# Two steps of a fused convolution kernel: LN2's variance behind the activation's planes, the last attention product in bank 4, r1 in banks 5 and 6

## Chip, cores and metric

One Trainium2 chip, one core. The metric is the device time of one execution in microseconds (us); a smaller time is better.

## The reference

Input is x, 8 images of 32 channels and 32 x 32 pixels, float32. Two blocks follow each other.

- Block 0: layer norm over the last axis (LN1); q, k and v each by a 1x1 and a 3x3 convolution; channel attention in 8 heads of 4 channels (scores between channels, softmax, product with v); an output product `o_w`; sum with x (called x1 in the kernel). Then LN2, gate and info (each a 1x1 and a 3x3 convolution, 64 channels), gelu(gate) * info, a 1x1 convolution `r1`, and the sum with x1 (called x2).
- Block 1: a 3x3 convolution (`conv1`), instance norm, leaky relu; on its result a 3x3 convolution `conv2` and a mask (sigmoid of a 3x3 convolution); q, k and v by 1x1 convolutions of the masked activation; attention of each pixel over its 3x3 neighbours; `out1 * mask + (1 - mask) * out2`, and the sum with x2.

## The kernel before, in words

The images are worked on in four pairs (0 to 3). A tile has 128 partitions: 4 blocks of 8 image rows times 32 channels. Each engine runs a program of its own, written out by hand; `Signal` objects are semaphores that count the steps of a pair. Nothing is reordered: what stands behind a waiting instruction on its engine, or on the queue of SP, waits with it.

The loop has two steps, `step(0, True)` and `step(1, False)`. A step of pair p runs block 1 of pair p, the gate, info and `r1` of pair p+1, the attention front (q, k, v, scores, head softmax) of pair p+2 and, where `norm` is true, LN1 of pair p+3. A prologue runs ahead of them, and a tail follows with block 1 of pairs 2 and 3 and the gate and info of pair 3.

TensorE's order in a step (line 1580): `qk` of p+2, `conv1` of p with the two small averages for the instance norm, `gram`, `v_by_head`, `mask_conv`, `by_head`, `conv2`, `window_q`, then the nine taps of `gate_info(p+1)` dealt out between `window_k`, `window_scores`, `window_v`, `probs_transposed` and `window_out`, and last `reduce_1(p+1)`. `gate_info` waits for LN2's rows of p+1 at its first tap and for their edge rows, brought by DMA, at its fourth. `window_k` waits for the halo rows of `xm`, also brought by DMA.

VectorE's order (line 1219): x1 and the centred LN2 of p+1, the statistics and the normalised activation of p (`inorm` to `in_planes`), `head_scores` of p+2, the second half of LN2 (`ln_apply`), `scaled_act`, `masked` (which writes `xm`), `head_mix`, the window softmax, `gated`, and the x2 sum with its planes. The variance for LN2 is a sum on VectorE (`ln_var`, L942), and its power -1/2 is taken by GpSimd (`rstd`, L486).

GpSimd (line 542) takes `complement` (omm, L511, one minus mask), `residual`, `rstd`, the instance norm's `inorm_rstd` and `scaled_weights`, and `final` (L531, L535). ScalarE evacuates PSUM and computes the exponentials, gelu, and a part of the shifted planes.

The queue of SP (line 433) takes in a step: loads for later pairs, `ln2_edges(p+1)` (L403, L404, wait for LN2's rows), `halo(p)` (L409, L410, wait for `xm`), LN1's planes or `ln2_edges(p+2)`, and `store(p)`, which waits for `final`.

PSUM has 8 banks. Of those that matter: the gate and info of pairs 1 to 3 lie in banks 0 to 3, the front's scores in bank 3, q of the windows in bank 4 (later the second half of the transposed values), keys and scores of the windows in banks 5 and 6, the window output in bank 5. The attention product of pair 3 stood in bank 3 and that of pair 2 in bank 7; `r1` of pairs 1 and 2 stood in banks 1 and 6.

Of the kernel before, what the change touches and what calls it, by code (L numbers as in the profile page):

```python
# [34 lines left out]
PAIRS = B // 2  # L35
# [62 lines left out]
def build(nc, x, shape_consts, vectors, w1_qkv, w3_qkv, w1_gi, w3_gi, conv_w, l1_qkv, r1_t, out):  # L98
    with ExitStack() as ctx:
# [211 lines left out]

        def attn_bank(pair):

            return 7 if pair == PAIRS - 2 else 3

        def r1_banks(pair):
            return (0, 1) if pair in (0, PAIRS - 1) else (1, 6)

        def values_banks(early):

# [148 lines left out]
        def _(pool):  # L469
# [12 lines left out]
            def rstd(n, pair):  # L482

                g, rs = g_ln[n], g_rs[n]
                pool.wait_ge(g.sem, g.at(pair, 5))
                nc.gpsimd.tensor_tensor(ln_s[n][:, 3, :], ln_s[n][:, 2, :], neg_half[:, :], ALU.pow)\  # L486
                  .then_inc(rs.sem, 1)
# [7 lines left out]
            def scaled_weights(pair):  # L495

                pool.wait_ge(g_inr.sem, g_inr.done(pair))
                pool.wait_ge(g_c2.sem, g_c2.before(pair))
                for i in range(2):
                    by_channel = inorm_v[0:3 * C, I_RSTD, i:i + 1].broadcast_to([3 * C, 2 * 3 * C])  # L500
                    nc.gpsimd.tensor_tensor(w_in[:, i, :, :, :].rearrange("p k y o -> p (k y o)"),
                                            w_conv[:, 1:3, :, :].rearrange("p k y o -> p (k y o)"),
                                            by_channel, ALU.mult).then_inc(g_win.sem, 1)
# [34 lines left out]
            def in_planes_copied(pair):  # L538

                pool.wait_ge(planes_by["in"]["dve"].sem, planes_by["in"]["dve"].done(pair))  # L540

            def step(pair, norm):
                complement(pair)
                if norm:
                    rstd(0, pair + 3)
                residual(pair)
                if norm:
                    rstd(1, pair + 2)
                    inorm_rstd(pair + 1)
                    scaled_weights(pair + 1)  # L550
                    in_planes_copied(pair + 1)
                    final(pair, pair)
                else:
                    rstd(1, pair + 2)
                    final(pair, pair)
                    inorm_rstd(pair + 1)
                    scaled_weights(pair + 1)
# [25 lines left out]
            rstd(1, 0)  # L583
            rstd(0, 2)
            pool.wait_ge(s_diag, 16 * (1 + R + 2))
            rstd(1, 1)
            inorm_rstd(0)
            scaled_weights(0)
            step(0, True)
            step(PAIRS - 3, False)  # L590
            but_last, last = PAIRS - 2, PAIRS - 1
# [11 lines left out]
        def _(act):  # L603
# [55 lines left out]
            def gelu(pair, i):  # L659
                act.wait_ge(g_i.sem, g_i.done(pair))  # L660
                act.wait_ge(g_gi.sem, g_gi.before(pair))
                nc.scalar.activation(gate[:, 2 * i:2 * i + 2, :], gate_banks(pair, i)[:, :, 0:BLK], ACT.Gelu)\  # L662
                  .then_inc(g_gelu.sem, 1)
# [76 lines left out]
            def pv_evac(pair):  # L740
                act.wait_ge(g_pv.sem, g_pv.done(pair))
                act.wait_ge(g_fin.sem, g_fin.before(pair))
                nc.scalar.activation(pv[:, :], ps[:, 5, :], ACT.Identity, bias=vec[:, V_BV:V_BV + 1])\  # L743
                  .then_inc(g_pv_sb.sem, 1)
# [4 lines left out]
            def x2_planes(pair):  # L749
                planes("x2", x2[pair % 2], sh_x2, g_x2, g_c1, pair)  # L750
# [4 lines left out]
            def step(pair, norm):  # L755
                load_exp_table()
                squares(1, pair + 1)
                conv1_evac(pair)
                qk_t_evac(pair + 2, 0)
                qk_t_evac(pair + 2, 1)  # L760
                in_planes(pair)
                v4_evac(pair + 2)
                tanh_mask(pair)
                if norm:
                    squares(0, pair + 3)
                head_exp(pair + 2)
                q_evac(pair)
                k_evac(pair)
                out1_evac(pair)
                key_windows(pair)  # L770
                if not norm:
                    squares(1, pair + 2)
                window_exp(pair)
                v_evac(pair)
                load_gelu_table()
                probs_t(pair)
                gelu(pair + 1, 0)
                gelu(pair + 1, 1)
                x2_planes(pair + 1)
                pv_evac(pair)  # L780

            act.wait_ge(s_vec, 16)
            load_exp_table()
# [57 lines left out]
        def _(dve):  # L841
# [97 lines left out]
            def ln_var(n, pair):  # L939
                g, sq = g_ln[n], g_sq[n]  # L940
                dve.wait_ge(sq.sem, sq.done(pair))
                nc.vector.reduce_sum(ln_s[n][:, 1, :], ln_q[n][:, :, :], AX.X).then_inc(g.sem, 1)  # L942
                dve.wait_ge(g.sem, g.at(pair, 4))
                nc.vector.tensor_scalar(ln_s[n][:, 2, :], ln_s[n][:, 1, :], 1.0 / W, EPS, ALU.mult, ALU.add)\  # L944
                  .then_inc(g.sem, 1)
# [195 lines left out]
            def in_planes(pair):  # L1141
                planes("in", act_c, sh_in, g_lr, g_c2, pair)
# [75 lines left out]

            def step(pair, norm):
                ln2_center(pair + 1)  # L1220
                ln_var(1, pair + 1)
                inorm(pair)
                inorm_mean(pair)
                center(pair)
                lrelu(pair)
                variance(pair)
                in_planes(pair)
                head_scores(pair + 2)
                ln_apply(1, pair + 1)
                scaled_act(pair)  # L1230
                if norm:
                    ln1_center(pair + 3)
                head_max(pair + 2)
                masked(pair)
                if norm:
                    ln_var(0, pair + 3)
                head_mix(pair + 2)
                if norm:
                    ln_apply(0, pair + 3)
                    ln1_neighbours(pair + 3)  # L1240
                else:
                    ln2_center(pair + 2)
                window_softmax(pair)
                if not norm:
                    ln_var(1, pair + 2)
                window_probs(pair)
                if norm:
                    planes("ln1", ln1_out, sh_ln1, g_ln[0], g_v4, pair + 3)
                    gated(pair + 1, 0)
                    gated(pair + 1, 1)  # L1250
                else:
                    ln_apply(1, pair + 2)
                    gated(pair + 1, 0)
                    gated(pair + 1, 1)
                x2_all(pair + 1)
# [70 lines left out]
        def _(pe):  # L1326
# [253 lines left out]
            def step(pair, norm):  # L1580
                if is_first(pair):
                    pe.wait_ge(g_x2.sem, g_x2.done(pair))
                qk(pair + 2, 0)
                conv1(pair)
                qk(pair + 2, 1, (0,))
                average_mean(pair)
                qk(pair + 2, 1, (1,))
                average_var(pair)
                gram(pair + 2)
                v_by_head(pair + 2)  # L1590
                mask_conv(pair)
                by_head(pair + 2)
                conv2(pair)
                front_read(pair + 2)
                window_q(pair)
                if norm:
                    gate_info(pair + 1, GI_TAPS[0:2])
                    window_k(pair)
                    gate_info(pair + 1, GI_TAPS[2:3])
                else:  # L1600
                    attn_out(pair + 2)
                    window_k(pair)
                    pe.wait_ge(g_x1.sem, g_x1.done(pair + 2))
                    gate_info(pair + 1, GI_TAPS[0:1])
                window_scores(pair)
                window_v(pair)
                gate_info(pair + 1, GI_TAPS[3 if norm else 1:6])
                probs_transposed(pair)
                gate_info(pair + 1, GI_TAPS[6:9])
                window_out(pair)  # L1610
                if norm:
                    attn_out(pair + 2)
                reduce_1(pair + 1)

            pe.wait_ge(s_busy, 1)
# [30 lines left out]
            step(0, True)  # L1646
            step(PAIRS - 3, False)
            but_last, last = PAIRS - 2, PAIRS - 1
            pe.wait_ge(g_x2.sem, g_x2.done(but_last))
            gate_info(last, GI_TAPS[0:3])  # L1650
            conv1(but_last)
            gate_info(last, GI_TAPS[3:4])
            average_mean(but_last)
            gate_info(last, GI_TAPS[4:5])
            average_var(but_last)
            gate_info(last, GI_TAPS[5:9])
            mask_conv(but_last)
            reduce_1(last)
            conv2(but_last)
# [89 lines left out]
```

## Time and profile before

| what | value |
|---|---|
| median of 2 runs | 195.39 us (195.26 to 195.53) |
| profiled execution, own time | 197.29 us |
| its span, first to last instruction | 195.4 us |
| granted TensorE clock, mean | 0.981 |
| TensorE matmul busy | 172.5 us (88%) |
| VectorE busy | 150.6 us (77%) |
| ScalarE busy | 103.2 us (53%) |
| GpSimd busy | 68.6 us (35%) |

Times in the views are counted from the start of the span. Step 0 takes TensorE from about 53 to 93 us, step 1 to 136, the tail to 191. An engine's busy share is a mean over stages with different limits, so the stages are read one by one. PE is TensorE, PEld its weight loads, DVE VectorE, ACT ScalarE, POOL GpSimd, SPq the queue of SP.

### The profile page before, as it was taken

How to read it: one execution, taken by the hardware profiler on the slowest of the kernel's cores; microseconds unless marked ns; L12 is line 12 of the kernel's file. 1: busy time of each engine (PE TensorE's matmuls, PEld its weight loads, DVE VectorE, ACT ScalarE, POOL GpSimd, SP SyncE). 2: the span in 40 equal slices, each digit the busy share in tenths (PEclk: the TensorE clock that was granted, in tenths of full speed). 3: DMA queues.
4: the chain of work that ended last, by engine and by line, in shares of the span. 5: the costliest groups of instructions: out<-in, count | busy, mean ns of one | idle time of the engine just before them, and what ended most of it. 6: DMA issues, size and time to landing. Idle time of an engine off the chain costs nothing. (4 is left out here: it accounts for less than half of the span.)

```text
span 195.4 us, 7264 instructions
## 1 busy us (share of the span) xinstructions
PE 172.5 (88%) x3156; PEld 113.9 (58%) x3156; DVE 150.6 (77%) x362; ACT 103.2 (53%) x187; POOL 68.6 (35%) x62
## 2 busy tenths in 40 slices
PE   0999989899699989999799969998899977999980
PEld 0559339584477447777665555874556435676750
DVE  7899699985697997895989965953659658992762
ACT  2176482207673732685857215744719738848540
POOL 7600801450006417700046531830134033740580
PEclk9999999999789999999999997999999999999999
DMA  6522023002410000120000220000010000000003
GB/s 187 114 64 60 2 68 96 0 14 57 109 55 2 3 12 14 43 72 3 0 3 0 83 49 3 3 9 10 3 57 5 3 11 2 7 11 3 3 0 111
DMA packets 12224, 6.62 MB, mean 34 GB/s; under 512 B 10080, under 2 KB 10560, under 8 KB 12192
## 3 DMA queue, kind: packets, MB, share of 16 engines
q1 hardware_dynamic: 11952, 5.57, 11.1%
q8 instruction: 25, 0.41, 0.9%
q10 hardware_dynamic: 240, 0.58, 0.8%
q14 instruction: 7, 0.06, 0.1%
HBM read 3.30 MB, written 1.05 MB: 22 GB/s over the span
## 5 line engine op out<-in xcount | busy, mean ns | idle before, releaser
L486 POOL TENSOR_TENSOR ln_s<-ln_s,neg_half 128x16 f32<-128x16 f32 x7 | 20.4, 2915 | 56.7 <-DVE ln_s L944 56.6
L1446 PE MATMUL ps<-ln_rows,w_gi 32*64 32x256 f32 x1152 | 34.5, 378 | 1.1 <-DVE x L1079 0.8
L1446 PEld LDWEIGHTS ps<-ln_rows,w_gi 32*64 32x64 f32 x1152 | 25.1, 131 | 9.1 <-issue 4.3
L1387 PEld LDWEIGHTS ps<-w_qk,sh_ln 128*128 128x128 f32 x192 | 23.3, 198 | 3.7 <-issue 2.5
L1387 PE MATMUL ps<-w_qk,sh_ln 128*128 128x128 f32 x192 | 24.2, 283 | 0.5 <-DVE sh_ln L355 0.4
L1487 PE MATMUL ps<-sh_in,w_in 96*32 96x256 f32 x384 | 22.6, 381 | 0.5 <-DVE sh_in L334 0.5
L1487 PEld LDWEIGHTS ps<-sh_in,w_in 96*32 96x32 f32 x384 | 11.6, 110 | 10.3 <-DVE sh_in L334 2.9
L623 ACT ACTIVATE sh_ln<-ln_out 32x256 f32<-32x256 f32 (+1 forms) x24 | 12.1, 502 | 9.6 <-DVE ln_out L922 4.8
L623 ACT ACTIVATE sh_x<-x 32x496 f32<-32x496 f32 (+1 forms) x20 | 12.3, 616 | 7.4 <-DVE x L1079 5.3
L1360 PE MATMUL ps<-sh_x,w_conv 96*32 96x512 f32 x96 | 11.1, 595 | 3.0 <-ACT sh_x L623 3.0
L511 POOL TENSOR_TENSOR omm<-ones,msk 128x512 f32<-128x512 f32 x4 | 7.2, 1796 | 18.4 <-DVE msk L1155 18.4
L334 DVE COPY sh_in<-act_c 32x496 f32<-32x496 f32 (+1 forms) x28 | 13.2, 473 | 0.4
L623 ACT ACTIVATE sh_in<-act_c 32x496 f32<-32x496 f32 (+1 forms) x20 | 12.3, 617 | 2.3 <-DVE act_c L1137 2.0
L518 POOL TENSOR_TENSOR res<-out,x 128x512 f32<-128x512 f32 x4 | 5.1, 1277 | 19.7 <-ACT out L689 18.5
L1070 DVE TENSOR_TENSOR gi<-ps,gate 128x512 f32<-128x512 f32 x8 | 5.2, 686 | 8.7 <-ACT gate L662 8.7
L334 DVE COPY sh_x<-x 32x496 f32<-32x496 f32 (+1 forms) x28 | 11.5, 411 | 0.5
L1397 PE MATMUL ps<-sh_ln,w_v 128*32 128x512 f32 x96 | 11.5, 598 | 0.0
L1353 PE MATMUL ps<-busy 128*128 128x512 bf16 x38 | 11.2, 436 | 0.0
L736 ACT ACTIVATE p_t<-ps 64x512 f32<-64x512 f32 x14 | 8.3, 591 | 4.5 <-PE ps L1560 4.2
L1174 DVE TENSOR_REDUCE wsm<-ps 128x8 f32<-128x480 f32 x8 | 5.2, 651 | 6.4 <-PE ps L1549 6.4
L702 ACT ACTIVATE k_h<-ps,vec 128x340 f32<-128x340 f32 x8 | 3.9, 540 | 10.0 <-PE ps L1521 10.0
L531 POOL TENSOR_TENSOR dif<-pv,omm 128x512 f32<-128x512 f32 x3 | 4.1, 1356 | 13.7 <-ACT pv L743 12.4
(144 smaller groups left out, 331.8 us busy)
## 6 DMA issues: line engine op xcount, KB each, us to landing
sh_ln<-ln_out SPq DMA_DIRECT2D x20, 64.0 KB, 2.1
x_res<-in_x SPq DMA_DIRECT2D x4, 256.0 KB, 3.3
out_x<-out_s SPq DMA_DIRECT2D x4, 256.0 KB, 2.7
x_norm<-in_x SPq DMA_DIRECT2D x3, 256.0 KB, 2.9
kc<-in_shape_consts ACTq DMA_DIRECT2D x1, 450.0 KB, 4.2
w3b<-in_w_gi SPq DMA_DIRECT2D x1, 288.0 KB, 4.9
x_norm<-in_x SPq DMA_DIRECT2D x2, 128.0 KB, 2.7
ln_rows<-ln_rows SPq DMA_DIRECT2D x8, 25.5 KB, 1.9
```

The costliest lines, as they stand in the source:

```text
L334: ins = copy(plane(planes)[C * s:C * s + C, :, 1 + RH * r:1 + RH * r + RH, cut_left:cut_left + n], src[C * r:C * r + C, :, :].rearrange("p ...
L486: nc.gpsimd.tensor_tensor(ln_s[n][:, 3, :], ln_s[n][:, 2, :], neg_half[:, :], ALU.pow)\
L511: nc.gpsimd.tensor_tensor(omm[pair % 2][:, :], ones[:, :], msk[:, :], ALU.subtract).then_inc(g.sem, 1)
L623: return nc.scalar.activation(o, i, ACT.Copy)
L736: nc.scalar.activation(p_t[rows, 4 * R * t:4 * R * t + 4 * R, h, :], ps[rows, values_banks(early)[t], :].rearrange("p (q m) -> p q m", m=T ...
L1070: nc.vector.tensor_tensor(gi[:, 2 * i:2 * i + 2, :], gate_banks(pair, i)[:, :, BLK:BANK], gate[:, 2 * i:2 * i + 2, :], ALU.mult).then_inc( ...
L1353: nc.tensor.matmul(ps[:, bank, at:BANK], busy[:, 0:P], busy[:, 0:BANK - at], start=True, stop=True)
L1360: mm = nc.tensor.matmul(ps[C * r:C * r + C, bank, :], weight(dy), plane(planes)[:, :, RH * r + dy:RH * r + dy + RH, 0:W], start=(dy == 0), ...
L1387: mm = nc.tensor.matmul(to, sh_ln1[pair % 2][:, d, i, WD * y:WD * y + P], w_qk[:, dy, :, :, :].rearrange("p d m c -> p (d m c)"), start=(d ...
L1397: mm = nc.tensor.matmul(ps[C * d:C * d + C, 2, :], w_v[:, dy, :], sh_ln1[pair % 2][:, d, :, WD * dy:WD * dy + WD * H], start=(dy == 0), st ...
L1446: mm = nc.tensor.matmul(ps[EC * i:EC * i + EC, gate_bank(pair, r), BLK * m:BLK * m + BLK], w_gi[rows, dx, m, dy, :], xs[rows, i, dy:dy + R ...
L1487: mm = nc.tensor.matmul(ps[C * r:C * r + C, bank, BLK * i:BLK * i + BLK], w_in[:, i, k, dy, :], plane(sh_in)[:, i, RH * r + dy:RH * r + dy ...
```

## The change

- PSUM: `attn_bank(3)` is bank 4 instead of 3, and `r1_banks` of pairs 1 and 2 are 5 and 6 instead of 1 and 6.
- VectorE: in a step `ln_var(1, p+1)` stands behind `in_planes(p)`, and `ln_apply(1, p+1)` behind `masked(p)`.
- GpSimd: `inorm_rstd` and `scaled_weights` of p+1 stand ahead of `rstd(1, p+2)`, in the prologue too.
- ScalarE: `pv_evac(p)` stands ahead of `x2_planes(p+1)`.
- TensorE: in step 1 the first row of `v_by_head(3)` stands ahead of `conv1(1)`; `attn_out(3)` stands behind two gate taps and a wait for `q_sb`; a third tap stands between `window_k` and the scores; the wait for x1 of pair 3 stands in front of `window_v`. `reduce_1` waits for `pv_sb`. In the tail the wait for pair 2's x2 sum is gone, and four taps instead of three stand ahead of `conv1(2)`.

The program of SP is not changed.

```diff
@@ -311,10 +311,10 @@
 
         def attn_bank(pair):
 
-            return 7 if pair == PAIRS - 2 else 3
+            return {PAIRS - 2: 7, PAIRS - 1: 4}.get(pair, 3)
 
         def r1_banks(pair):
-            return (0, 1) if pair in (0, PAIRS - 1) else (1, 6)
+            return (5, 6) if 0 < pair < PAIRS - 1 else (0, 1)
 
         def values_banks(early):
 
@@ -545,9 +545,9 @@
                     rstd(0, pair + 3)
                 residual(pair)
                 if norm:
-                    rstd(1, pair + 2)
                     inorm_rstd(pair + 1)
                     scaled_weights(pair + 1)
+                    rstd(1, pair + 2)
                     in_planes_copied(pair + 1)
                     final(pair, pair)
                 else:
@@ -583,9 +583,9 @@
             rstd(1, 0)
             rstd(0, 2)
             pool.wait_ge(s_diag, 16 * (1 + R + 2))
-            rstd(1, 1)
             inorm_rstd(0)
             scaled_weights(0)
+            rstd(1, 1)
             step(0, True)
             step(PAIRS - 3, False)
             but_last, last = PAIRS - 2, PAIRS - 1
@@ -776,8 +776,8 @@
                 probs_t(pair)
                 gelu(pair + 1, 0)
                 gelu(pair + 1, 1)
+                pv_evac(pair)
                 x2_planes(pair + 1)
-                pv_evac(pair)
 
             act.wait_ge(s_vec, 16)
             load_exp_table()
@@ -1218,20 +1218,20 @@
 
             def step(pair, norm):
                 ln2_center(pair + 1)
-                ln_var(1, pair + 1)
                 inorm(pair)
                 inorm_mean(pair)
                 center(pair)
                 lrelu(pair)
                 variance(pair)
                 in_planes(pair)
+                ln_var(1, pair + 1)
                 head_scores(pair + 2)
-                ln_apply(1, pair + 1)
                 scaled_act(pair)
                 if norm:
                     ln1_center(pair + 3)
                 head_max(pair + 2)
                 masked(pair)
+                ln_apply(1, pair + 1)
                 if norm:
                     ln_var(0, pair + 3)
                 head_mix(pair + 2)
@@ -1581,35 +1581,37 @@
                 if is_first(pair):
                     pe.wait_ge(g_x2.sem, g_x2.done(pair))
                 qk(pair + 2, 0)
+                if not norm:
+                    v_by_head(pair + 2, (0,))
                 conv1(pair)
                 qk(pair + 2, 1, (0,))
                 average_mean(pair)
                 qk(pair + 2, 1, (1,))
                 average_var(pair)
                 gram(pair + 2)
-                v_by_head(pair + 2)
+                v_by_head(pair + 2, range(0 if norm else 1, 3))
                 mask_conv(pair)
                 by_head(pair + 2)
                 conv2(pair)
                 front_read(pair + 2)
                 window_q(pair)
-                if norm:
-                    gate_info(pair + 1, GI_TAPS[0:2])
-                    window_k(pair)
-                    gate_info(pair + 1, GI_TAPS[2:3])
-                else:
+                gate_info(pair + 1, GI_TAPS[0:2])
+                if not norm:
+                    pe.wait_ge(g_q_sb.sem, g_q_sb.done(pair))
                     attn_out(pair + 2)
-                    window_k(pair)
+                window_k(pair)
+                gate_info(pair + 1, GI_TAPS[2:3])
+                window_scores(pair)
+                if not norm:
                     pe.wait_ge(g_x1.sem, g_x1.done(pair + 2))
-                    gate_info(pair + 1, GI_TAPS[0:1])
-                window_scores(pair)
                 window_v(pair)
-                gate_info(pair + 1, GI_TAPS[3 if norm else 1:6])
+                gate_info(pair + 1, GI_TAPS[3:6])
                 probs_transposed(pair)
                 gate_info(pair + 1, GI_TAPS[6:9])
                 window_out(pair)
                 if norm:
                     attn_out(pair + 2)
+                pe.wait_ge(g_pv_sb.sem, g_pv_sb.done(pair))
                 reduce_1(pair + 1)
 
             pe.wait_ge(s_busy, 1)
@@ -1646,14 +1648,13 @@
             step(0, True)
             step(PAIRS - 3, False)
             but_last, last = PAIRS - 2, PAIRS - 1
-            pe.wait_ge(g_x2.sem, g_x2.done(but_last))
-            gate_info(last, GI_TAPS[0:3])
+            gate_info(last, GI_TAPS[0:4])
             conv1(but_last)
-            gate_info(last, GI_TAPS[3:4])
+            gate_info(last, GI_TAPS[4:5])
             average_mean(but_last)
-            gate_info(last, GI_TAPS[4:5])
+            gate_info(last, GI_TAPS[5:6])
             average_var(but_last)
-            gate_info(last, GI_TAPS[5:9])
+            gate_info(last, GI_TAPS[6:9])
             mask_conv(but_last)
             reduce_1(last)
             conv2(but_last)
```

## Rows read from the trace of the kernel before

**Rows 1.** Timeline, PE, step 0: start, us, engine, line, operation, count, [idle before, releaser]

```profile
56.86 2.78 PE L1360 MATMUL ps<-sh_x,w_conv 96*32 96x512 f32 x24
...
66.75 2.80 PE L1487 MATMUL ps<-sh_in,w_in 96*32 96x256 f32 x48
...
73.24 1.26 PE L1511 MATMUL ps<-xm,w_bd 128*128 128x128 f32 x8 [0.65 <-DVE xm L1161]
74.43 1.99 PE L1446 MATMUL ps<-ln_rows,w_gi 32*64 32x256 f32 x64
76.35 1.41 PE L1521 MATMUL ps<-xm,w_bd 128*128 128x340 f32 x4
```

**Rows 2.** Timeline, PE, step 1 and the tail's start

```profile
96.81 2.78 PE L1360 MATMUL ps<-sh_x,w_conv 96*32 96x512 f32 x24 [1.20 <-ACT sh_x L623]
...
107.17 2.80 PE L1487 MATMUL ps<-sh_in,w_in 96*32 96x256 f32 x48
...
115.75 1.56 PE L1423 MATMUL ps<-v,mix 128*128 128x256 f32 x4 [1.50 <-DVE mix L1055]
117.09 2.47 PE L1521 MATMUL ps<-xm,w_bd 128*128 128x340 f32 x4
...
129.70 1.09 PE L1560 MATMUL ps<-kc,prob 128*128 128x128 f32 x8
...
140.35 2.78 PE L1360 MATMUL ps<-sh_x,w_conv 96*32 96x512 f32 x24 [0.40 <-ACT sh_x L623]
```

**Rows 3.** Windows in step 1: PE, PEld, DVE, ACT, POOL busy, PEclk, DMA, GB/s

```profile
116.00:118.00 2.00, 2.00 (x6) 1.54 (x6) 0.66 (x1) 0.00 (x0) 0.00 (x0) 0.58 0.00 0
118.00:120.00 2.00, 2.00 (x19) 0.78 (x26) 1.90 (x4) 0.39 (x1) 0.00 (x0) 0.57 0.00 0
```

**Rows 4.** The page: clock in 40 slices of 4.9 us, and a costliest group

```profile
PEclk9999999999789999999999997999999999999999
...
L486 POOL TENSOR_TENSOR ln_s<-ln_s,neg_half 128x16 f32<-128x16 f32 x7 | 20.4, 2915 | 56.7 <-DVE ln_s L944 56.6
```

**Rows 5.** Timeline, DVE, step 0

```profile
58.19 0.69 DVE L942 TENSOR_REDUCE ln_s<-ln_q 128x16 f32<-128x512 f32 x1
58.91 0.18 DVE L944 TENSOR_SCALAR ln_s<-ln_s 128x16 f32<-128x16 f32 x1
...
67.52 0.68 DVE L951 TENSOR_TENSOR ln_d<-ln_d,ln_s 128x512 f32<-128x512 f32 x1
68.23 0.69 DVE L968 TENSOR_TENSOR ln_rows<-vec,ln_d 128x512 f32<-128x512 f32 x1
...
72.40 0.69 DVE L1161 TENSOR_TENSOR xm<-msk,act_in 128x512 f32<-128x512 f32 x1
```

**Rows 6.** Timeline, SP's queue, step 0: the halo's two issues

```profile
73.12 0.59 SPq L409 DMA_DIRECT2D xm<-xm  x1
73.76 0.61 SPq L410 DMA_DIRECT2D xm<-xm  x1
```

**Rows 7.** Timeline, DVE and POOL, step 1

```profile
108.56 1.60 POOL L535 TENSOR_TENSOR out_s<-dif,res 128x512 f32<-128x512 f32 x1
...
109.07 1.65 DVE L968 TENSOR_TENSOR ln_rows<-vec,ln_d 128x512 f32<-128x512 f32 x1
...
112.15 0.69 DVE L1161 TENSOR_TENSOR xm<-msk,act_in 128x512 f32<-128x512 f32 x1
112.19 1.79 POOL L511 TENSOR_TENSOR omm<-ones,msk 128x512 f32<-128x512 f32 x1 [2.03 <-DVE msk L1155]
...
113.15 0.86 DVE L1042 TENSOR_TENSOR sm<-sm 128x8 f32<-128x8 f32 x1
```

**Rows 8.** Timeline, tail: last pair's second halo issue, and `window_k` behind it

```profile
173.28 0.61 SPq L410 DMA_DIRECT2D xm<-xm  x1
...
175.32 0.87 PEld L1521 LDWEIGHTS ps<-xm,w_bd 128*128 128x128 f32 x4 [0.41 <-DMA xm<-xm]
```

**Rows 9.** Timeline, DVE, step 1: the last window probabilities

```profile
127.94 0.66 DVE L1189 TENSOR_TENSOR prob<-prob,wsm 128x480 f32<-128x480 f32 x1
```

## The prediction

> **What bounds the kernel now.** I read the page's slices and costliest groups first, then TensorE's timeline through the two steps of the loop, then VectorE, GpSimd and the SP queue over the same stretches, then the granted clock by windows. TensorE bounds both steps. In step 0 its only wait between `conv1` and `reduce_1` is 0.65 us ahead of `window_q` [rows 1], so whatever holds it there adds to the end one for one. In step 1 it waits 1.20 us for pair 1's x2 planes and 1.50 us for pair 3's `mix` [rows 2]. After that second wait the granted clock is at 1.2 GHz for most of four microseconds (0.58 and 0.57 of full speed as means) [rows 3], and `window_k` takes 2.47 us instead of 1.41 [rows 1, 2]. The page shows the two places where the clock falls as its slices of 7 and 8, and of 7 [rows 4]. Behind step 1 the tail starts at pair 2's x2 sum. `conv1` of that pair stood at 140.35, held by ScalarE's planes [rows 2].
>
> **What is decisive: the queue of SP, which the diff does not touch.** A step issues `ln2_edges(pair+1)` and then `halo(pair)`, in that order. Before, LN2's rows were done at 68.92 [rows 5], the edges left at once, SP stood idle, and the halo left at 73.12 and 73.76 right behind `xm` (done 73.09) [rows 5, 6]. `window_k` needs the halo and TensorE reached it at 76.35 without a wait [rows 1]. Now `ln_apply(1, pair+1)` stands behind `masked(pair)`. So the edges cannot leave before `xm` is done, and the halo is queued behind them.
>
> **Step 0, part by part.** (1) VectorE ahead of `xm` loses `ln_apply` (67.52 to 68.84, 1.32 us by the next start) and gains `ln_var` (0.69 + 0.18 + gaps, 0.90) [rows 5]: `xm` ends at 73.09 - 0.42 = 72.67. Taking `ln_var` away from ahead of `inorm` gains nothing here, as `inorm` waited for `conv1`.
>
> (2) `ln_apply` then takes 1.40 us (67.52 to 68.92) [rows 5], but GpSimd's `complement` (omm) has been waiting for `xm`. Step 1 of before shows what happens when both want SBUF operands: omm was issued at 112.19, `xm` ended at 112.84, omm ended at 113.98, and a small VectorE product that started at 113.15 ended at 114.01, just behind it; and `ln_shift` took 1.65 us beside GpSimd's `final` instead of 0.69 [rows 5, 7]. The added wait is 0.96 us by the one and at most 1.14 by the other. I take 1.0; the lower bound is 0, if VectorE goes first. LN2's rows are done at 72.67 + 1.0 + 1.40 = 75.07 (74.07 without the hold).
>
> The Trainium skill (SBUF — State Buffer, Who interferes with whom) says that a VectorE instruction with two SBUF inputs and a GpSimd instruction that reads SBUF exclude each other for the whole instruction, whichever comes first. The trace agrees with 0.96 us [rows 5, 7]. With 1.14 for each of the four holds that I count in the two steps the sum would be 0.6 us higher.
>
> (3) The edges leave at 75.10, and with 0.64 us from issue to issue (73.12 to 73.76) [rows 6] the second halo DMA leaves at 77.05. The last pair shows a halo that was waited for: issued at 173.28, `window_k` began at 175.32, 2.04 us later [rows 8]. So `window_k(0)` begins at 79.09 instead of 76.35: **+2.74** (78.09, +1.74, without the hold).
>
> (4) TensorE has `window_q` until about 74.1, waits for LN2's rows until 75.2, runs two taps (1.99 us [rows 1]), and then waits some 1.9 us for the halo. The wait of 1.50 us in step 1 was followed by the lower clock, while 1.20 us was not [rows 2, 3]. So I expect the lower clock here: `window_k` alone then costs 2.47 - 1.41 = 1.06 us more [rows 1, 2]. I take **+1.1**, with 0 and 1.5 (its neighbours too) as ends. Queued behind `window_k` on TensorE are the third tap, the scores, and everything up to `reduce_1(1)`; ScalarE's `k_evac` and `key_windows` and VectorE's `window_softmax` wait with them, and nothing in step 0 has room to take it back. Step 0: **+3.84**, ends +1.74 and +4.4.
>
> **Step 1, in the times of before.** (5) `v_by_head`'s first row fills the 1.20 us ahead of `conv1(1)`, but `conv1` still starts when the planes are there, and the work saved later lies under VectorE's planes of `act_c`: nothing. (6) `ln_var(1, 2)` no longer delays `inorm(1)`. From `conv1` to `mask_conv` step 0, which had no such delay, took 66.75 - 56.86 = 9.89 us, step 1 107.17 - 96.81 = 10.36 [rows 1, 2]: a gain of 0.47, up to `window_q` at about 112.6. (7) GpSimd: scaled weights come first, then `rstd(1, 2)`, which now waits for `ln_var` behind the planes (about 107.6) and takes 2.92 us [rows 4], and behind it `final(0)`, ready at 110.6. That is when `masked(1)`, `ln_scale` and `ln_shift` want SBUF. Three GpSimd products (two of `final`, then omm) and VectorE's three take turns: `xm` at 112.5 and LN2's rows at 112.5 + 1.0 + 0.69 + 1.0 + 0.69 = 115.9. Without holds: 112.9. (8) The edges leave at 115.95, the second halo at 117.9, so the halo allows `window_k(1)` at 119.9. TensorE: the two taps start at 116.0 after a wait of 2.1 us and take 1.99 + 1.06 at the lower clock, `attn_out(3)` 1.56, so `window_k(1)` runs from 120.6 to 122.0; before, it ended at 119.56 [rows 2]. That is +2.4. The wait for `q_sb` in front of `attn_out` is free, since `q_evac` lies under the taps.
>
> (9) What comes back: two taps (1.99 us [rows 1]) already lie ahead of the scores. Before, TensorE bounded the transposes of the probabilities, from 119.56 to 129.70 (10.14 us); without two taps it needs 8.15, so VectorE's last probabilities bound them, which ended at 128.60, 9.04 after `window_k` [rows 2, 9]. Now that is 131.1, and the second half of the transposes ends at about 131.7 instead of 130.79: **+0.9**. Without holds, `window_k(1)` waits for store, load, edges and halo issues behind `final` (113.3 + five issues + 2.04 = 118.4), ends at 119.9, and the transposes end at 129.5: **-1.3**. (10) `reduce_1` in banks 5 and 6 waits for `pv_evac`. That runs beside VectorE's second `gated`, on which `reduce_1` waits anyway: 0, and 0.7 (one ScalarE operation) if it came behind `x2_planes`' inputs.
>
> **Tail.** (11) Four taps instead of three run at once behind `reduce_1(2)`, without waiting for the x2 sum. But `conv1(2)` waits for the x2 planes at the same distance from that sum as before (0.40 us of wait behind three taps, [rows 2]). The later taps lie under the planes of `act_c`: nothing, and no more than 0.4 to gain. (12) With `pv_evac` first, GpSimd's `final(1)` starts while VectorE copies x2 planes. Between 0 and one hold (1.0) I take **+0.4**.
>
> **Sum.** 3.84 + 0.9 + 0.4 = +5.1 us. The profiled execution took 197.29 us (span 195.4 and 1.9 around it), 1.0% above the runs' median of 195.39; added to the median, the sum gives **200.5 us**.
>
> **Rivals.** *The queue alone with the lower clock*: VectorE is not held by GpSimd at `ln_apply` (for it: omm was issued only after `msk`; against: [rows 7]). Step 0 +1.74 + 1.06, step 1 -1.3: +1.5, **196.9 us**. *The taps pay for the queue* (not slower): the two taps ahead of the scores and the wait for `mix` that is gone give the 1.3 us of step 1 in full, and the clock stays at 2.4 GHz, as it did after 1.20 us. Step 0 then loses 1.74: +0.44, **195.8 us**. It decides if `window_k(0)` starts before 78.2 on an undiminished clock; the wait of 1.9 us speaks against it. *The change does more than I see*: faster by 2% needs 3.9 us, more than the waits of 0.65, 1.20 and 1.50 us give together; perhaps 191 us.
>
> **How the numbers follow.** About 2% is what a measurement of this kernel can tell from no change, so the bounds are 191.5 and 199.3. Holds, queue and clock together: 0.50, own range 199.0 to 202.3 (upper ends: 4.4, 1.5 in step 1, 1.0 in the tail). Queue and clock: 0.28. Taps pay: 0.18. More than I see: 0.04. The first is the likeliest, so 200.5; the range 195.6 to 202.0 takes in the first three but for their edges. Slower 0.50, same 0.46, faster 0.04.
>
> **What the profile would show.** Step right or wrong by: the edges' first issue right behind `ln_shift` and the halo 1.3 us behind it; a wait of TensorE for the DMA of `xm` ahead of `window_k` in step 0; the granted clock behind it; `ln_scale` or `ln_shift` of 1.6 us beside omm and `final`; in step 1 `window_k` behind `attn_out`, and transposes that follow VectorE's last product. If `window_k` of step 0 follows the taps without a wait, the main step is wrong.

## The result, and the profile after

The changed kernel takes 201.8 us (median of 11 runs, 200.13 to 203.84) against 195.95 us for the kernel before (10 runs): ratio 1.028, 95% interval 1.0246 to 1.0313, slower. All ratios leave out single executions that took over 1.5% longer than the fastest of the same kernel. Timed again beside the first experiments it was 200.97 against 196.26 us, ratio 1.0232 (1.0185 to 1.0279). Its profiled execution took 200.84 us with a span of 199.1; the one of before 197.29 with 195.4. So the profiles differ by 3.6 us and the medians by 4.7 to 5.9. Why is told in the section on the prediction.

The page of the changed kernel, TensorE's share and the granted clock in slices (before: [rows 4]):

```profile
PE 172.0 (86%) x3156; PEld 113.5 (57%) x3156; DVE 153.0 (77%) x362; ACT 103.0 (52%) x187; POOL 68.5 (34%) x62
...
PEclk9999999999999999999999997999999999999998
```

TensorE does the same work, and its share falls: the time went into waits. The slices of the lower clock near 50 us are gone, the one in step 1 has stayed.

SP's queue in step 0 (before: [rows 6]):

```profile
74.86 0.62 SPq L403 DMA_DIRECT2D ln_rows<-ln_rows  x1
...
76.18 0.61 SPq L409 DMA_DIRECT2D xm<-xm  x1
76.83 0.61 SPq L410 DMA_DIRECT2D xm<-xm  x1
```

TensorE, from `conv1(0)` to `conv1(2)` (before: [rows 1, 2]):

```profile
56.71 2.78 PE L1360 MATMUL ps<-sh_x,w_conv 96*32 96x512 f32 x24 [0.34 <-ACT sh_x L623]
...
74.89 1.99 PE L1446 MATMUL ps<-ln_rows,w_gi 32*64 32x256 f32 x64 [1.07 <-DVE ln_rows L968]
78.83 1.38 PE L1521 MATMUL ps<-xm,w_bd 128*128 128x340 f32 x4 [1.95 <-issue]
...
99.26 2.78 PE L1360 MATMUL ps<-sh_x,w_conv 96*32 96x512 f32 x24 [0.20 <-ACT sh_x L623]
...
109.14 2.80 PE L1487 MATMUL ps<-sh_in,w_in 96*32 96x256 f32 x48 [0.74 <-DVE sh_in L334]
...
118.35 3.32 PE L1446 MATMUL ps<-ln_rows,w_gi 32*64 32x256 f32 x64 [1.99 <-DVE ln_rows L968]
121.60 1.44 PE L1423 MATMUL ps<-v,mix 128*128 128x256 f32 x4
122.88 1.31 PE L1521 MATMUL ps<-xm,w_bd 128*128 128x340 f32 x4
...
132.58 1.41 PE L1560 MATMUL ps<-kc,prob 128*128 128x128 f32 x8
...
138.60 0.88 PE L1459 MATMUL ps<-gi,w_r 64*32 64x256 f32 x16 [0.81 <-ACT pv L743]
...
144.16 2.78 PE L1360 MATMUL ps<-sh_x,w_conv 96*32 96x512 f32 x24 [1.04 <-DVE sh_x L334]
```

VectorE (before: [rows 5, 7]): `xm` and the two halves of `ln_apply` (`ln_scale`, L951, and `ln_shift`, L968) in step 0, the same in step 1, and the x2 planes at the head of the tail:

```profile
71.72 0.69 DVE L1161 TENSOR_TENSOR xm<-msk,act_in 128x512 f32<-128x512 f32 x1
72.33 1.78 DVE L951 TENSOR_TENSOR ln_d<-ln_d,ln_s 128x512 f32<-128x512 f32 x1
74.14 0.69 DVE L968 TENSOR_TENSOR ln_rows<-vec,ln_d 128x512 f32<-128x512 f32 x1
...
113.30 1.65 DVE L1161 TENSOR_TENSOR xm<-msk,act_in 128x512 f32<-128x512 f32 x1
114.87 1.75 DVE L951 TENSOR_TENSOR ln_d<-ln_d,ln_s 128x512 f32<-128x512 f32 x1
116.66 1.64 DVE L968 TENSOR_TENSOR ln_rows<-vec,ln_d 128x512 f32<-128x512 f32 x1
...
140.27 3.79 DVE L334 COPY sh_x<-x 32x512 f32<-32x512 f32 x7
```

In the kernel before, the x2 planes and `reduce_1(2)` of TensorE ahead of them:

```profile
135.05 1.24 PE L1459 MATMUL ps<-gi,w_r 64*32 64x256 f32 x16 [0.45 <-DVE gi L1070]
137.08 2.96 DVE L334 COPY sh_x<-x 32x512 f32<-32x512 f32 x7
```

GpSimd of the changed kernel beside VectorE:

```profile
71.76 1.79 POOL L511 TENSOR_TENSOR omm<-ones,msk 128x512 f32<-128x512 f32 x1 [1.32 <-DVE msk L1155]
...
112.96 1.44 POOL L531 TENSOR_TENSOR dif<-pv,omm 128x512 f32<-128x512 f32 x1
114.48 1.60 POOL L535 TENSOR_TENSOR out_s<-dif,res 128x512 f32<-128x512 f32 x1
116.04 1.71 POOL L511 TENSOR_TENSOR omm<-ones,msk 128x512 f32<-128x512 f32 x1
...
139.97 1.27 POOL L535 TENSOR_TENSOR out_s<-dif,res 128x512 f32<-128x512 f32 x1
```

The granted clock behind the wait of step 0 and behind that of step 1 (columns as in [rows 3]):

```profile
78.00:80.00 2.00, 1.17 (x4) 0.68 (x4) 1.32 (x2) 0.00 (x0) 0.62 (x1) 1.00 0.12 21
...
120.00:122.00 2.00, 2.00 (x33) 1.06 (x18) 0.45 (x2) 0.00 (x0) 0.00 (x0) 0.50 0.26 39
```

The halo now leaves at 76.18 and 76.83, behind the edges, 3.8 and 4.4 us after `xm` was done (72.41). TensorE waits 1.07 us for LN2's rows and 1.95 us for the halo in step 0, and 1.99 us for LN2's rows in step 1. For the wait of 1.95 us the profile names no releaser (`issue`); the kernel waits for the halo there, and `window_k` starts 2.00 us behind the second halo issue, as it did 2.04 us behind it in [rows 8]. In step 1 three GpSimd products and three VectorE products take turns, each of the latter 1.0 us longer than its 0.69. Each of them, and `ln_scale` of step 0, ends 0.54 to 0.56 us behind the GpSimd product that runs beside it. The stretch from `conv1(0)` to `conv1(2)` is 87.45 us long; before it was 140.35 - 56.86 = 83.49. Of the 3.96 us, 2.60 lie in step 0 (42.55 against 39.95) and 1.36 in step 1 with the tail's head (44.90 against 43.54). From `conv1(2)` to `conv1(3)` both take 17.38 us.

### The profile page after: what moved, and what is told of

It is laid out like the page before. It is cut to its first block and busy times, and to the rows that moved or that the text cites. A ratio compares the mean times of both kernels' runs of the same rounds, so it can differ in the third digit from the quotient of the medians.

```text
span 199.1 us, 7265 instructions
## 1 busy us (share of the span) xinstructions
PE 172.0 (86%) x3156; PEld 113.5 (57%) x3156; DVE 153.0 (77%) x362; ACT 103.0 (52%) x187; POOL 68.5 (34%) x62
## 5 line engine op out<-in xcount | busy, mean ns | idle before, releaser
L1446 PE MATMUL ps<-ln_rows,w_gi 32*64 32x256 f32 x1152 | 36.0, 389 | 3.4 <-DVE ln_rows L968 3.4
L1446 PEld LDWEIGHTS ps<-ln_rows,w_gi 32*64 32x64 f32 x1152 | 25.6, 133 | 11.4 <-issue 4.1
L492 POOL TENSOR_TENSOR inorm_v<-inorm_v,neg_half 128x2 f32<-128x2 f32 x4 | 3.7, 916 | 53.4 <-DVE inorm_v L1130 53.4
L334 DVE COPY sh_x<-x 32x496 f32<-32x496 f32 (+1 forms) x28 | 12.3, 441 | 0.5
```

Of the source, the lines that this page charges most:

```text
L334: ins = copy(plane(planes)[C * s:C * s + C, :, 1 + RH * r:1 + RH * r + RH, cut_left:cut_left + n], src[C * r:C * r + C, :, :].rearrange("p ...
L1446: mm = nc.tensor.matmul(ps[EC * i:EC * i + EC, gate_bank(pair, r), BLK * m:BLK * m + BLK], w_gi[rows, dx, m, dy, :], xs[rows, i, dy:dy + R ...
```

## The experiments

All ratios are to the kernel before, timed beside the run on the same chip. The table puts them beside the two stretches (in us) that each profile shows.

| run | conv1(0) to conv1(1) | conv1(1) to conv1(2) | ratio to before (95%) |
|---|---|---|---|
| before | 39.95 | 43.54 | 1 |
| a0: changed kernel | 42.56 | 44.94 | 1.0232 (1.0185 to 1.0279) |
| e1: halo first | 42.14 | 44.38 | 1.0206 (1.0162 to 1.0250) |
| e2: LN2 back | 40.30 | 41.45 | 0.9966 (0.9939 to 0.9993) |
| e3: final(1) late | 42.56 | 45.05 | 1.0258 (1.0203 to 1.0313) |
| e4: LN2 move alone | 42.55 | 46.67 | 1.0319 (1.0263 to 1.0375) |
| e5: omm late | 42.80 | 45.86 | 1.0196 (1.0126 to 1.0266) |
| e6: matmuls in the waits | 43.59 | 45.23 | 1.0327 (1.0276 to 1.0377) |
| e7: e2 and e3 | 39.95 | 40.83 | 0.9936 (0.9906 to 0.9966) |
| e10: e1 and residual late | 40.58 | 44.70 | 1.0129 (1.0080 to 1.0178) |
| e11: final(0) first | 43.87 | 43.36 | 1.0239 (1.0195 to 1.0283) |
| e12: e7, r1 as before | 40.31 | 40.86 | 0.9939 (0.9915 to 0.9964) |
| e13: four edits | 40.57 | 42.73 | 1.0043 (1.0009 to 1.0077) |

Two theories stood against each other. By the first, the move of LN2 costs the time, through SP's queue and through holds: VectorE's operations last longer while a GpSimd operation runs beside them. By the rivals it is the new banks and their waits, or the lower clock.

### The changed kernel again (a0)

> The changed kernel itself, beside the three that follow on the same chip. All theories: about 5.5 us above the kernel before (ratio 1.025 to 1.031). In its profile window_k of step 0 about 6.4 us behind xm's end, with the halo issued behind the edges; whether the clock falls behind that wait is open.

Measured: ratio 1.0232, the same waits, and the clock at its full level behind the halo's wait. It follows that the profile of the changed kernel is no single event.

### Which part carries the loss: e2 and e4

e2 puts LN2's order back on VectorE and GpSimd; e4 is the kernel before with that move alone.

```diff
 (e2, from the changed kernel, VectorE; GpSimd's order goes back likewise)
                 ln2_center(pair + 1)
+                ln_var(1, pair + 1)
                 inorm(pair)
...
-                ln_var(1, pair + 1)
                 head_scores(pair + 2)
+                ln_apply(1, pair + 1)
...
                 masked(pair)
-                ln_apply(1, pair + 1)
```

> The changed kernel with the order of LN2 put back on VectorE (ln_var behind ln2_center, ln_apply behind head_scores) and on GpSimd (rstd ahead of inorm_rstd); banks, TensorE's and ScalarE's orders stay as changed. Queue-and-holds theory: step 0 as before, step 1 gains 2.3 us (two taps ahead of the scores, no wait for mix), the tail loses 0.8 (final beside the x2 planes): 1.5 us faster than before, ratio 0.992. Bank theory: reduce_1's wait for pv and the rest of the bank change carry the loss: 4 us or more slower than before.

> The kernel before with the move of LN2 alone (VectorE and GpSimd), banks and orders of TensorE and ScalarE as before. Queue-and-holds theory: step 0 loses 2.5 us as in the changed kernel; in step 1 attn_out(3) waits for a later mix and window_k for the halo, 2.4 us more, with no taps ahead to give it back: 4.9 us slower, ratio 1.025. Bank theory: within 1 us of the kernel before.

TensorE in step 1 of e2: two taps, `attn_out(3)` and `window_k` without a wait among them:

```profile
115.05 1.99 PE L1446 MATMUL ps<-ln_rows,w_gi 32*64 32x256 f32 x64
116.96 1.13 PE L1423 MATMUL ps<-v,mix 128*128 128x256 f32 x4
117.93 1.31 PE L1521 MATMUL ps<-xm,w_bd 128*128 128x340 f32 x4
```

and in e4, `attn_out(3)` and `window_k`:

```profile
120.13 2.08 PE L1423 MATMUL ps<-v,mix 128*128 128x256 f32 x4 [4.13 <-DVE mix L1055]
122.00 2.53 PE L1521 MATMUL ps<-xm,w_bd 128*128 128x340 f32 x4
```

The move of LN2 alone is slower by 3.2%, at least as much as the whole change (the two intervals overlap); without it the rest is 0.3% faster than before. So the banks and their waits are not the loss. e4 was expected at +4.9 us and lost 6.3 (0.0319 of 196.3): its wait for `mix` is 4.13 us, and behind it `window_k` runs at the lower clock (2.53 us). e2 gained 0.7 instead of 1.5 us; its stretch is 1.74 us shorter in the profile (81.75 against 83.49).

### The queue: e1 and e10

```diff
 (e1, from the changed kernel, SP)
+                if norm:
+                    halo(pair)
                 ln2_edges(pair + 1)
-                halo(pair)
+                if not norm:
+                    halo(pair)
 (e10 as well, GpSimd)
                     rstd(0, pair + 3)
+                    pool.wait_ge(g_ln[0].sem, g_ln[0].done(pair + 3))
                 residual(pair)
```

> The changed kernel with SP's halo(0) ahead of ln2_edges(1) in step 0 only; step 1 keeps its order. Queue theory: the halo leaves at xm's end, window_k(0) follows the two taps without a wait and is 1.9 us earlier, so about 1.9 us less than the changed kernel (ratio to before about 1.018). Clock or bank theory (the cost is the lower clock, or reduce_1's wait in banks 5 and 6): within 0.3 us of the changed kernel.

> The halo first in step 0, as in the run of that edit alone, and GpSimd's residual(0) waiting until LN1's neighbour copies of pair 3 are done. Theory from that run: with the halo early, residual meets those two copies (1.18 and 1.36 us instead of 0.22 and 0.27) and the softmax, and with it the transposes, waited 1.3 us. So the copies are short again, the transposes wait 0.3 us at most, and step 0 is 1.3 us shorter than with the halo alone, 1.7 less than the changed kernel. Rival: VectorE is the bound of step 0 anyway, and no more than 0.3 us comes back.

TensorE in step 0 of e1: `window_k`, and the two halves of the transposes (lines are three higher than in the changed kernel):

```profile
77.96 1.41 PE L1524 MATMUL ps<-xm,w_bd 128*128 128x340 f32 x4
...
88.30 0.63 PE L1563 MATMUL ps<-kc,prob 128*128 128x128 f32 x4 [0.46 <-ACT v_t L714]
89.79 0.63 PE L1563 MATMUL ps<-kc,prob 128*128 128x128 f32 x4 [0.87 <-DVE prob L1192]
```

VectorE's two neighbour copies of LN1 in e1, and GpSimd's first product of `residual` beside them:

```profile
81.68 1.18 DVE L982 COPY ln_out<-ln_out 128x112 f32<-128x112 f32 x1
82.78 1.36 DVE L983 COPY ln_out<-ln_out 128x224 f32<-128x224 f32 x1
```

```profile
81.04 1.74 POOL L521 TENSOR_TENSOR res<-out,x 128x512 f32<-128x512 f32 x1 [1.28 <-ACT out L692]
```

The same two copies in e10:

```profile
81.58 0.22 DVE L983 COPY ln_out<-ln_out 128x112 f32<-128x112 f32 x1
81.71 0.27 DVE L984 COPY ln_out<-ln_out 128x224 f32<-128x224 f32 x1
```

In e1 `window_k` follows the taps without a wait and comes 2.0 us earlier (20.11 us behind `conv1(0)`, 22.12 in the changed kernel), as expected. But only 0.4 us of it arrives at `conv1(1)`, where 1.9 us had been expected. `out1` comes earlier too, so GpSimd's `residual` meets LN1's copies, which take 1.18 and 1.36 us; the window softmax is late, and the transposes wait 0.46 and 0.87 us. With `residual` held back the copies are short, and step 0 is 40.58 us long: all 2.0 us arrive, and the ratio falls to 1.0129. The wait that was taken away had hidden another hold behind it.

### The holds: e5, e11 and e3

```diff
 (e5, from the changed kernel, GpSimd)
             def step(pair, norm):
+                if norm:
+                    pool.wait_ge(g_ln[1].sem, g_ln[1].done(pair + 1))
                 complement(pair)
 (e11, from the changed kernel, GpSimd)
                     scaled_weights(pair + 1)
-                    rstd(1, pair + 2)
                     in_planes_copied(pair + 1)
                     final(pair, pair)
+                    rstd(1, pair + 2)
 (e3, from the changed kernel, GpSimd)
                     rstd(1, pair + 2)
+                    pool.wait_ge(planes_by["x2"]["dve"].sem, planes_by["x2"]["dve"].done(pair + 1))
                     final(pair, pair)
```

> The changed kernel with GpSimd's complement(p) waiting for LN2's rows of p+1, in step 0 only. Hold theory: ln_scale takes 0.69 us instead of 1.78, LN2's rows, the edges, the halo and window_k of step 0 come 1.1 us earlier: 1.0 us less than the changed kernel. If ln_scale's 1.78 has another cause, nothing changes.

> The changed kernel with GpSimd's final(0) ahead of rstd(1, 2) instead of behind it. Hold theory for step 1: final then runs beside VectorE's ln_var and head_scores, xm(1) takes 0.69 us instead of 1.65, rstd ends 1.7 us later and only omm still meets ln_scale or ln_shift: LN2's rows of pair 2 come 1.3 us earlier, and with them the taps and the edges, and step 1 is 1.3 us shorter than in the changed kernel. If xm's and LN2's long operations have another cause, step 1 stays as it is.

> The changed kernel with GpSimd's final(1) waiting for VectorE's x2 planes of pair 2. Hold theory for the tail: VectorE's seven copies take 2.96 us again instead of 3.79, conv1(2) waits 0.4 us instead of 1.04: 0.7 us less than the changed kernel. If the long copies have another cause (the x2 sum, ScalarE beside them), nothing changes.

`ln_scale` of step 0 in e5:

```profile
73.53 0.68 DVE L953 TENSOR_TENSOR ln_d<-ln_d,ln_s 128x512 f32<-128x512 f32 x1
```

`xm(1)` in e11, and TensorE's `window_k` and third tap in its step 0:

```profile
114.17 0.69 DVE L1161 TENSOR_TENSOR xm<-msk,act_in 128x512 f32<-128x512 f32 x1
```

```profile
78.36 1.63 PE L1521 MATMUL ps<-xm,w_bd 128*128 128x340 f32 x4 [1.95 <-issue]
79.92 2.01 PE L1446 MATMUL ps<-ln_rows,w_gi 32*64 32x256 f32 x32
```

VectorE's x2 planes in e3:

```profile
141.42 2.96 DVE L334 COPY sh_x<-x 32x512 f32<-32x512 f32 x7
```

At their places all three do what was expected: `ln_scale` 0.68 us instead of 1.78, `xm(1)` 0.69 instead of 1.65, seven copies 2.96 instead of 3.79. That shows that GpSimd's products make VectorE's operations long. In the whole time the gains of about 1 us don't stand apart. e5's times overlap the changed kernel's (its profile is of an execution with the lower clock in four places, so only the place is read). e3's stretch from the copies to `conv1(2)` is 0.6 us shorter (3.28 against 3.89), the ratio no better than the changed kernel's two. In e11 step 1 is 1.5 us shorter. About 1.0 us of it is the hold, as the taps start 18.04 us behind `conv1(1)` instead of 19.09; the other 0.5 goes with the clock, which stayed at its full level in that step (see e1's step 1 below). But the clock fell in step 0: `window_k` took 1.63 us, the tap 2.01 instead of 1.12, and step 0 was 1.3 us longer. Four of its other five executions had the same mean clock (0.990 or 0.991), so the fall may be theirs too; the fifth had 1.000 and was no faster (200.56 us).

### The clock: e6

```diff
 (from the changed kernel, TensorE)
                 window_q(pair)
+                stay_busy(4 if norm else 8, 5)
                 gate_info(pair + 1, GI_TAPS[0:2])
+                if norm:
+                    stay_busy(8, 5)
```

> The changed kernel with matmuls on a constant operand (stay_busy, bank 5) in the waits ahead of the two taps (4 in step 0, 8 in step 1) and ahead of window_k in step 0 (8). Waits theory: the granted clock stays at 2.4 GHz in both steps, but in step 1 the halo then bounds window_k, as it does in the run with the halo first, whose profile has no low clock there: 0.5 us less than the changed kernel, a little more in executions where the clock falls in step 0 too; ratio to before about 1.022. Clock theory (the lower clock is most of the loss): 2 us or more come back, ratio below 1.015.

The halo's second issue and `window_k` in step 0 of e6, then its first issue and `window_k` in step 1:

```profile
76.84 1.65 SPq L410 DMA_DIRECT2D xm<-xm  x1
...
120.74 1.41 SPq L409 DMA_DIRECT2D xm<-xm  x1
```

```profile
79.88 1.38 PE L1521 MATMUL ps<-xm,w_bd 128*128 128x340 f32 x4 [1.16 <-issue]
...
124.18 1.38 PE L1521 MATMUL ps<-xm,w_bd 128*128 128x340 f32 x4 [1.42 <-issue]
```

The two taps of step 1 in e1:

```profile
119.07 1.99 PE L1449 MATMUL ps<-ln_rows,w_gi 32*64 32x256 f32 x64 [1.99 <-DVE ln_rows L971]
```

The mean granted clock was 1.000 in the profile, and no slice is low. Yet the run is slower, not faster: 1.0327, where the two theories had about 1.022 and less than 1.015. The second halo issue of step 0 took 1.65 us where it takes 0.61 in the changed kernel, `window_k` came 23.15 us behind `conv1(0)` instead of 22.12, and step 0 grew by the same 1.04 us. That shows once more that the halo's time goes into the end one for one. In step 1 the first halo issue took 1.41 us instead of 0.61, and `window_k` waited for the halo there. Why these issues took longer stays open, and because of them e6 does not price the clock by itself.

e1 prices it. Its step 1 has the changed kernel's wait of 1.99 us for LN2's rows, but the clock stayed at its full level behind it: the two taps take 1.99 us instead of 3.32. `window_k` then waits 0.63 us for the halo, and the stretch is 44.38 us long instead of 44.90. So the lower clock in step 1 costs about 0.5 us and isn't the bulk of the loss. e6's step 1 without the 0.80 us of the long issue comes to the same (44.43).

### Four edits together, and a faster version: e13, e7, e12

e13 holds the edits of e1, e10, e11 and e3, but not that of e5. e7 is e2 with the edit of e3. e12 is e7 with r1 back in its old banks:

```diff
 (e12, from e7)
-            return (5, 6) if 0 < pair < PAIRS - 1 else (0, 1)
+            return (0, 1) if pair in (0, PAIRS - 1) else (1, 6)
...
-                if not norm:
-                    v_by_head(pair + 2, (0,))
...
-                v_by_head(pair + 2, range(0 if norm else 1, 3))
+                v_by_head(pair + 2)
...
+            pe.wait_ge(g_x2.sem, g_x2.done(but_last))
-            gate_info(last, GI_TAPS[0:4])
+            gate_info(last, GI_TAPS[0:3])
...
```

> The changed kernel with all four edits at once: halo(0) ahead of the edges, residual(0) behind LN1's neighbour copies, final(0) ahead of rstd(1, 2), final(1) behind the x2 planes. If the queue and the holds are the loss, they add up: step 0 gives back 2.0 us, step 1 1.3, the tail 0.6, 3.9 of the 4.0 us by which conv1(0) to conv1(2) had grown: ratio to before 0.997 to 1.006. If a further cause carries a part of it: above 1.01.

> LN2's order put back, banks and the rest as changed, and GpSimd's final(1) behind VectorE's x2 planes. Theory: the 0.7 us of the tail's hold comes off the run with LN2's order alone put back: about 1.3 us (ratio 0.993) faster than the kernel before.

> LN2's order put back and final(1) behind the x2 planes, as in the fastest run so far (ratio 0.9936), and r1 of the middle pairs back in banks 1 and 6, with v_by_head's rows together again and the tail's wait for the x2 sum with three taps ahead of conv1(2). By the prediction these parts bring nothing: within 0.3 us of that run. If banks 5 and 6 carry the gain: 1 us slower than it, level with the kernel before.

`conv1(2)` in e7:

```profile
137.99 2.78 PE L1361 MATMUL ps<-sh_x,w_conv 96*32 96x512 f32 x24 [0.43 <-ACT sh_x L624]
```

`ln_scale` in e13, step 0 and step 1, and TensorE's two taps behind it:

```profile
72.70 1.77 DVE L956 TENSOR_TENSOR ln_d<-ln_d,ln_s 128x512 f32<-128x512 f32 x1
...
113.14 1.78 DVE L956 TENSOR_TENSOR ln_d<-ln_d,ln_s 128x512 f32<-128x512 f32 x1 [0.78 <-POOL ln_s L489]
```

```profile
75.25 1.99 PE L1451 MATMUL ps<-ln_rows,w_gi 32*64 32x256 f32 x64 [1.07 <-DVE ln_rows L973]
...
115.70 1.99 PE L1451 MATMUL ps<-ln_rows,w_gi 32*64 32x256 f32 x64 [1.11 <-DVE ln_rows L973]
```

In e13 the stretch is 83.30 us, 4.15 less than in the changed kernel, and the ratio 1.0043, inside the expected bounds. So the queue and the holds are the bulk of the loss; about 0.5 us of the 4.15 is the clock, which stayed at its full level in step 1. But they are not all of what LN2's move costs. e7, which has LN2's old order and the same banks, has a stretch of 80.78 us, 2.5 less than e13. In e13 `ln_scale` is still held by omm in both steps (1.77 and 1.78 us), and TensorE still waits 1.07 and 1.11 us for LN2's rows. In e5, which holds omm back in step 0, that wait is gone; whether its edit would take the rest from e13 was not run.

e7 is faster than both kernels (0.9936); there `conv1(2)` waits 0.43 us for ScalarE again, as before [rows 2]. e12 is level with it (0.9939): r1's banks, the early row of v and the tail's fourth tap bring nothing that can be measured. What is left of the change in e12, and of use, is `attn_out(3)` in bank 4 behind two taps, with the order of TensorE that goes with it in step 1 and `pv_evac` ahead of the planes; these parts were not run apart.

## Why the prediction was right, and where it was not

It gave 200.5 us, 195.6 to 202.0, and slower by over 2% at 0.50; 201.8 was measured. By its own steps, in distances from `conv1` of the step:

(1) to (3) held. `xm` ended 0.53 us earlier (0.42 forecast), `ln_scale` was held for 1.10 us (1.0), and `window_k(0)` came 2.63 us later (2.74). e5 shows the hold alone, e1 and e10 the queue. Each hold cost about 1.0 us, less than the 1.3 us that GpSimd's product takes by itself; VectorE's starts 0.34 to 0.62 us behind it. The rule that the prediction cites, that a VectorE instruction with two SBUF inputs and a GpSimd instruction that reads SBUF exclude each other (the Trainium skill, SBUF — State Buffer, Who interferes with whom), agrees with the 1.65, 1.75 and 1.64 us of step 1, each of which ends just behind a GpSimd product, and with e5 and e11, where the longer time goes with that product. Copies, which have one input, were held as well: LN1's in e1 and the x2 planes that e3 frees.

(4) failed as put. "So I expect the lower clock here: +1.1": behind the wait of 1.95 us the granted clock stayed at 1.00, and `window_k` took 1.38 us. Step 0 lost 2.60 us, not 3.84. The price was right where it applied, since e11's step 0 shows the clock falling behind the same wait and 1.3 us more. But a0, e3 and e4 have that wait without the fall. A wait of this length lowers the clock in some executions only; what decides was not found. That nothing in step 0 could take time back held: the 2.63 us of `window_k` came through as 2.60. What the step did not see is the hold behind the queue's delay. With the halo on time, e1's step 0 is still 1.56 us longer than e10's, where LN1's copies are not held.

(5) to (10) held. From `conv1(1)`, `mask_conv` came after 9.88 us instead of 10.36 (0.48 gained, 0.47 forecast). LN2's rows of pair 2 came after 19.0 us (19.1 forecast: 115.9 - 96.81), `window_k` ended after 24.9 (25.2), and the transposes ended 0.75 us later than before (0.9). `reduce_1` waited 0.81 us for `pv`, and ended 0.74 us later than before, which is what the transposes had lost: nothing of its own.

(11) held; e12 confirms it. (12) had the mechanism and two thirds of the size: the copies took 0.83 us longer (3.79 against 2.96) and cost `conv1(2)` 0.62, where 0.4 was put.

So the places lost 2.60 + 0.74 + 0.62 = 3.96 us, and 5.1 was forecast. That the total came close is partly luck: it added the sum to the median although the profile of before was no typical execution. The mean clock of that profile was 0.981, with two falls. Of the 52 executions of the kernel before beside the experiments, 42 had 0.99 or more, with a median of 196.0 us; the other ten lie near 197. Of 17 of the changed kernel, 16 had less than 0.99; the twelve of them between 0.982 and 0.99 have a median of 200.9 us. Typical against typical the loss is 4.9 us. The missing microsecond is about what the low clock cost step 1 of the profile of before, where `attn_out` and `window_k` took 1.56 and 2.47 us [rows 2] against 1.13 and 1.31 in e2. That is argued from the clocks, not shown by a run. If it holds, the 1.1 us that the clock did not cost in step 0 made up for the microsecond by which the profile of before was too long.

Of the rivals, the queue with the clock but without holds (196.9) falls by `ln_scale` of step 0 and the three long VectorE operations of step 1. The taps that pay for the queue (195.8) fall in the changed kernel; in e2 and e7, where there is no queue to pay for, the rest of the change gains 0.3 and 0.6%. A change that does more than was seen, faster by 2%, falls with the measured time.

## What to carry to other kernels

When an operation is moved on one engine, look at every queue that waits for its result and at what stands behind it there: SP wasn't in the diff, and the halo behind the edges cost 2 us. Products of 128x512 on GpSimd and on VectorE that were free to start together cost the later one about 1 us each here, so order such products by hand, and look again when a wait near them is removed, as a stall can hide the next. Before adding a sum from a profile to a median, compare the granted clock of the profiled execution with that of the other runs.

## What had not been expected of the hardware

The same wait of TensorE (1.94 to 1.95 us, with the same work ahead of it) was followed by the full clock in four profiles and by the lower one in e11. In e5, which lacks the wait of 1.07 us ahead of it, it was followed by the lower clock too (`window_k` 1.66 us). In e6, with matmuls of a constant operand in the waits, one halo DMA's issue took 1.65 us in step 0 and one 1.41 us in step 1, instead of 0.61, although SP's program was unchanged. And not every GpSimd operation holds VectorE: in step 0 of the changed kernel the power for LN1 runs on GpSimd from 75.72 for 2.90 us, and VectorE's products of `mix_p` beside it (76.13) take 0.49 us, though by the rule above they would wait for it.
